# Four chained sequence layers: the LSTM's step put ahead of the last plain layer's step in the tail

### Which function is being tuned?

```
# plain recurrent layer (first and last)
h = tanh(h @ Wh + x_t @ Wx + b)

# attention, per step l and head
K = [ak, k[l-1], k[l], k[l+1]];  V = [av, k[l-1], k[l], k[l+1]]
out = softmax(q . K / 8) @ V @ WO + b

# LSTM (third layer)
a = x_t @ Wx + b + h @ Wh
i, f, o = sigmoid(a[0:256]), sigmoid(a[256:512]), sigmoid(a[512:768]);  g = tanh(a[768:])
c = f * c + i * g;  h = o * tanh(c)

x = x + rnn0(x); x = x + attention(x); x = x + lstm(x); x = x + rnn3(x)
```

### What does the change do?

From slot 64 on, TensorE's LSTM products come ahead of the slot's plain state products, and ScalarE's LSTM gates come ahead of the slot's plain tanh. Nothing else moves, and earlier slots are as they were.

```diff
@@ ScalarE
             seed_rnn(0)
             for slot in range(SLOTS):
+                t = step_of(slot, LSTM)
+                if t is not None and slot >= T:
+                    lstm_gates(t)
                 rnn_tanh_step(slot)
                 if slot + 1 < SLOTS:
                     seed_rnn(slot + 1)
...
                 if u is not None and u % 2 == 0:
                     exponentials(u // 2)
-                t = step_of(slot, LSTM)
-                if t is not None:
+                if t is not None and slot < T:
                     lstm_gates(t)
                 v = step_of(slot, GATE_X)
...
@@ TensorE
             rnn_inputs(0)
             for slot in range(SLOTS):
+                t = step_of(slot, LSTM)
+                if t is not None and slot >= T:
+                    lstm_step(t)
                 rnn_step(slot)
-                t = step_of(slot, LSTM)
-                if t is not None:
+                if t is not None and slot < T:
                     lstm_step(t)
                 turn_rnn(slot)
```

### What does the profiler show before the change?

The page is one execution under the profiler, slowest core; times in us unless marked ns, Lnnn a source line. Parts: engine busy times, 40 slices in busy tenths (PEclk is TensorE's granted clock), DMA queues, the critical chain, the costliest instruction groups (busy, mean ns, idle before and its releaser), DMA issues.

```text
span 770.8 us, 12477 instructions
## 1 busy us (share of the span) xinstructions
PE 719.1 (93%) x3998; PEld 482.9 (63%) x3998; DVE 588.9 (76%) x965; ACT 456.4 (59%) x1025; POOL 420.1 (55%) x452
## 2 busy tenths in 40 slices
PE   5798899999999999999999999999999999888885
PEld 2365576667676767676666767676767666555442
DVE  1369988888979798888888897979888888773211
ACT  2444456666656565766666666757576666654562
POOL 0107875665656666566666565756665666553001
PEclk9999999999999999999999999999999999999999
DMA  8423110111202021211111110202121101000000
GB/s 318 172 83 116 34 35 21 29 28 30 54 21 56 22 55 28 55 28 35 36 41 42 42 42 22 55 22 56 28 57 28 42 22 34 14 14 2 14 14 14
DMA packets 21328, 35.93 MB, mean 47 GB/s; under 512 B 3472, under 2 KB 11152, under 8 KB 20624
## 3 DMA queue, kind: packets, MB, share of 16 engines
q1 hardware_dynamic: 21264, 35.14, 16.7%
HBM read 14.16 MB, written 4.19 MB: 24 GB/s over the span
## 4 chain that ended last, share of the span: by engine, by line
PE 76%; ACT 9%; DVE 8%; issue 5%; DMA 2%; SPq 0%; POOL 0%; DVEq 0%; ACTq 0%; POOLq 0%
PE ps_lstm L789 15%; PE ps_k L810 8%; PE ps_k L812 7%; PE ps_k L811 7%; PE ps_rnn L759 6%; PE ps_rnn L766 5%; PE ps_o L810 4%; PE ps_o L811 4%; PE ps_o L812 4%; PE ps_q L811 3%; PE ps_q L810 3%; PE ps_q L812 3%; PE ps_att L852 3%; PE ps_hid L778 3%; ACT gate_x L389 2%
## 5 line engine op out<-in xcount | busy, mean ns | idle before, releaser
L294 POOL TENSOR_TENSOR att<-relay_weight,relay_d 128x512 f32<-128x512 f32 x64 | 68.2, 1066 | 120.7 <-DVE relay_weight L615 113.0
L789 PE MATMUL ps_lstm<-lstm_wh,h 128*64 128x512 f32 x512 | 129.1, 599 | 4.6 <-ACT h L416 3.1
L648 DVE TENSOR_TENSOR weighing<-ps_q,key 128x1536 f32<-128x1536 f32 (+1 forms) x84 | 113.4, 1370 | 8.7 <-DMA key<-key 6.0
L299 POOL TENSOR_TENSOR weighing<-weighing 128x512 f32<-128x512 f32 x64 | 86.0, 1343 | 57.4 <-DVE weighing L627 57.4
L627 DVE TENSOR_TENSOR weighing<-ps_w,key 128x1536 f32<-128x1536 f32 (+1 forms) x84 | 113.4, 1369 | 1.1
L655 DVE TENSOR_REDUCE score<-weighing 128x24 f32<-128x1536 f32 x64 | 112.2, 1753 | 2.2
L389 ACT ACTIVATE gate_x<-ps_k 64x512 f32<-64x512 f32 x128 | 76.0, 593 | 63.2 <-PE ps_k L812 62.4
L344 ACT ACTIVATE rows<-ps_rnn 128x256 f32<-128x256 f32 (+1 forms) x80 | 30.4, 380 | 103.9 <-PE ps_rnn L766 103.6
L759 PE MATMUL ps_rnn<-rnn_w,X 128*64 128x256 f32 x512 | 89.1, 398 | 0.5 <-ACT ps_rnn L352 0.5
L304 POOL TENSOR_TENSOR att<-weighing 128x512 f32<-128x512 f32 x64 | 83.7, 1308 | 9.5 <-POOL weighing L301 0.4
L766 PE MATMUL ps_rnn<-rnn_w,hid 128*64 128x256 f32 x512 | 83.6, 381 | 0.0
(11 more groups left out here) (109 smaller groups left out, 1677.4 us busy)
## 6 DMA issues: line engine op xcount, KB each, us to landing
key<-key SPq DMA_DIRECT2D x128, 128.0 KB, 2.2
out<-X SPq DMA_DIRECT2D x16, 256.0 KB, 2.5
X<-x_in SPq DMA_DIRECT2D x10, 256.0 KB, 3.0
rnn_w<-rnn_in SPq DMA_DIRECT2D x2, 512.0 KB, 5.7
key<-wk_in SPq DMA_DIRECT2D x1, 1024.0 KB, 6.9
weighing<-wq_in SPq DMA_DIRECT2D x1, 1024.0 KB, 9.9
lstm_wh<-wv_in SPq DMA_DIRECT2D x1, 1024.0 KB, 13.0
X<-x_in SPq DMA_DIRECT2D x1, 1024.0 KB, 15.1
```

Of the source, the lines that this page charges most:

```text
L299: nc.gpsimd.tensor_tensor(mix[:, 0], mix[:, 0], mix[:, 1], ALU.add).then_inc(mix_pair, 1)
L648: last = nc.vector.tensor_tensor(prod[:, j:j + n], ps_q[:].unsqueeze(1).broadcast_to([P, n, HALF]), key[:, h, a:a + n], ALU.mult)
L789: last = nc.tensor.matmul(ps_lstm[half * N:(half + 1) * N], h2[:, k], lstm_wh[:, k, half], start=False, stop=(k == KT - 1), skip_group_che ...
```

### How long did it take before?

| what | value |
|---|---|
| median of 3 runs | 772.96 us (771.83 to 775.9) |
| the profiled execution | 772.58 us |
| its span in the profile | 770.8 us |
| TensorE matmul busy | 719.1 us (93%) |
| VectorE busy | 588.9 us (76%) |
| ScalarE busy | 456.4 us (59%) |
| GpSimd busy | 420.1 us (55%) |
| chain that ended last | TensorE 76%, ScalarE 9%, VectorE 8%, issue 5% |

### Faster or slower?

Change in run time: +0.48%.

The changed kernel takes 776.96 us as the median of 13 executions (774.21 to 778.57), the kernel before 772.45 us in the same sessions (770.1 to 775.9). The ratio is 1.0048 with a 95% interval of 1.0033 to 1.0064: slower by half a per cent.

A forecast was written before the change was run, and what follows sets the result against it. The last 16 slots were taken as bound by the chain of waits through the LSTM's loop. A gain of 6.8 us against costs of 11.6 us gave +4.8 us, so 777.5 us, range 773 to 781.5.

The forecast's parts named there:

- The gain, put at 6.8 us: Last 16 slots: LSTM products ahead of 0.86 us of state products save that in seven steps, half in two: -6.8 us.
- The turning later by 1.3 us: TensorE's turning of plain rows waits for products and tanh, 1.3 us later; odd steps' gate_x and next LSTM input 1.1-1.2 later.
- The cell tanh later by 0.4 us, 0.7 in even slots: ScalarE: late hidden-state copy delays the LSTM's cell tanh about 0.4 us every step; with x2's split, about 0.7 in even steps.
- The sum: Last 16 slots: gain of 6.8 us against costs of about 11.6 us, together +4.8 us.
- forecast cost of 11.6 us: Over 14 steps: later cell tanh, later gate projections in odd steps, and 1.3 us in steps bound by TensorE throughout.
- The way to not slower: Shorter queue waits than counted, TensorE at full clock before the projection, 1.7 us there and at an earlier stretch: about 771.5 us.

### Why was the prediction right?

The forecast was 777.5 us, a loss of 4.8 us, in a range of 773 to 781.5. The kernel takes 776.96 us, 0.48% above the kernel before. Direction and main mechanism came as forecast, and the size too, in part by luck. The larger of the stated chances, 0.57, stood on a loss of more than half a per cent, and 0.35 on a time within half a per cent; the measured loss lies just inside, and its interval (0.33 to 0.64%) leaves the side open.

The main cause of the loss is that the last plain layer's tanh, which ran under the LSTM's products before, runs behind them now, and that other work waits behind that tanh in the in-order lists of TensorE and ScalarE. Two runs show it. With ScalarE's half of the change alone, so that the tanh is late and no product is early, the kernel took 782.0 us against 773.15. With the three things that wait behind the tanh released (the turning of its rows, the copy of the hidden state ahead of the cell tanh, the seed of the query bank), the same order of products took 768.22 us: 8.7 us less than the changed kernel (7.5 us at a like clock, that is, between executions with the same mean granted clock of TensorE), and a ratio to the kernel before of 0.993 (0.9903 to 0.9958; 2.3 us at a like clock). In that run the turning was released by turning a constant tile in place of the tanh's result, so it shows the cause and is no kernel to use.

- *The gain, put at 6.8 us.* The prediction took 0.86 us in each of seven slots whose LSTM products wait for TensorE's queue, and half in two more. With the state products left out of the kernel before, five slots gained 0.82 to 0.89 us and a sixth 0.72, the last 16 slots were 4.9 us shorter and the time 767.88 us against 773.15. The price per slot was right; by this profile the count was too high. Slots whose LSTM products wait for their own state (as 73 and 75, 0.10 us each) gain nothing from an earlier place. The count is not settled, though: that run was granted less clock, its one execution at a like clock was 8.0 us faster, and leaving the products out saves time in slots where moving them could not.
- *The turning later by 1.3 us, which makes odd slots 1.1 to 1.2 us longer.* Right: behind the gates' start the copy of the hidden state, which follows the turning, comes 1.26 us later (1.76 instead of 0.50) and the copy of the gate projection's result 1.2 us later (3.16 instead of 1.96), and the odd slots 73 and 75 take 7.32 us instead of 6.27. Of that 1.05 us, 0.52 went away when the turning did not wait for the tanh. The other half stayed with all three things released, and is put down to the products' own time ahead of the turning.
- *The cell tanh later by 0.4 us, 0.7 in even slots.* Right in kind, and mixed in size: in slots 71 to 77 it starts about 0.31 us later in odd slots and 0.52 in even ones, but in slots 64 and 66 to 68 by 0.82 to 1.41 us. With the copy of the hidden state moved behind it the kernel took 772.26 us, 4.7 us less than the changed kernel; at a like clock it is 2.4 us, and the rest goes with TensorE's clock.
- *What the prediction did not see.* On ScalarE the query seed stands between the plain tanh and the gates up to slot 67, and in even slots up to 68 the attention's exponentials; the description of the kernel leaves both out. With the tanh late, the query projections of slots 66 and 67 waited 0.59 us for that seed. The wait was new in slot 67; the kernel before had it in slot 66 too. With the seed put ahead of the gates each of the two slots took 0.83 us less. Whether the exponentials cost anything was not tested.
- *The sum.* In the profiles the last 16 slots are 4.9 us shorter without the state products and 4.1 us longer with the change. With that gain of 4.9 and net loss of 4.1, the costs come to 9.0 us: by these figures the forecast gain was 1.9 us too high and the forecast cost of 11.6 us 2.6 too high, and the two errors cancel. That the sum of 4.8 us came out within 0.3 us of the 4.5 us between the two medians is in part luck. The prediction does not say how the 11.6 us spread over the 14 slots, so they cannot be checked slot by slot.
- *The way to not slower, TensorE keeping its clock.* It did not come: there are two half-clock stretches as before, in slots 72 and 74 instead of 70 and 74. But it was a real possibility: with the copy of the hidden state moved, only one stretch was left.

How many half-clock stretches each variant gets is observed here, not explained; no run set the clock by itself. So the 4.7 us of the copy's move can be split into path and clock only roughly.

### What carries over to other kernels?

When work moves ahead in an in-order list, ask of every engine what used to run in its shadow, and list all that stands behind that in each list: here 0.39 us of tanh lay hidden under 1.9 us of products, and exposing it, with what waits behind it, cost the kernel more than the move won. Then ask of each follower whether it can be moved out of the way. Here the copy could go behind the LSTM's cell tanh and the seed ahead of the gates, while the turning needs the tanh's result and was released only by leaving that out; of the kernels in the new order that were run, only the one with all three released was faster than the kernel before. Waits that stand behind one another do not add up singly: take them away together before saying what they cost. Count a gain only in slots where the thing moved is truly waiting for the queue; a slot that waits for its own data gains nothing.

### What did the hardware show unasked?

Executions of one kernel differ by TensorE's mean granted clock. The kernel before took 770.0 us in an execution at 0.996, 771.4 us at 0.993 (median of 10), 773.2 us at 0.991 (14) and 777.3 us at 0.984 (2). These 7 us are more than the change itself moves; at a like 0.993 the changed kernel took 776.7 us (4 executions), 5.3 us more. In slot 74 of the changed kernel TensorE stood idle 1.74 us until the low half of x2 arrived, worked at full clock for some 0.8 us and then fell to half for about 3.4 us. A gap of that kind was not always followed by such a stretch, and its length did not tell: in the kernel before gaps of 2.47 us stood in slots 72 and 74, and only that of slot 74 was followed by one; with the copy of the hidden state moved, gaps of 1.28 us stood in the same two slots, and only that of slot 72 was.
